# Layer 0 of a CIN tower: the squares as one fp32r pass over 128 rows, prepared by ScalarE

## The chip, the core and the metric

The kernel runs on one core of a Trainium2 chip. The metric is the device time of one execution in microseconds, the median over executions; the kernel before takes 513.59 us (median of 3, 512.73 to 515.25). One execution was also recorded by the hardware profiler.

## What is computed

A recommendation model looks up 32 embedding rows of 16 numbers for each of 512 samples. Three layers of a compressed interaction network (CIN) follow, then a small dense network. One CIN layer multiplies every field of the input by every row of the layer below, and mixes all products:

```python
z = (x0[:, :, None, :] * h[:, None, :, :]).reshape(B, F * G, E)
y = jax.nn.relu(jnp.einsum('oc,bce->boe', Ws[i], z) + bs[i][None, :, None])
# layers 0 and 1: half of y's 128 rows is kept, half is h of the next layer
```

In layer 0 h is x0 itself: 32 x 32 products, of which 496 pairs of different fields and 32 squares are distinct, since the weights of (a, b) and (b, a) can be added. Layers 1 and 2 have 32 x 64 = 2048 products each. The kept rows are summed over the 16 numbers of an embedding and go to the dense network: 272 to 512 to 256 to 1.

## The kernel before

**Chunks and tiles.** The 512 samples are cut into 16 chunks of 32. A chunk is 512 columns (32 samples by 16 numbers). Its 32 field rows are gathered by GpSimd (`look_up`, eight indirect DMAs into `emb`), stored to a scratch in HBM in nine half blocks of 16 rows (`BLOCKS`), and read back twice. `x_still` holds one tile in which each partition keeps one field (`STILL`, four DMAs of 32 rows). `x_rot` holds 16 tiles, in which partition p of tile t has scratch row p + t; it comes in two loads, tiles 0 to 5 (1536 KB) and tiles 6 to 15 (2560 KB).

**Layer 0** of a chunk is five tiles of products `x_rot[t] * near`, t = 0 to 4, where `near` is the still tile (copied by ScalarE into `x_near` in PSUM, `bring_near`, L632). VectorE makes tiles 0 to 3 in two instructions (L480, into the ring `prod`) and tile 4 in one, written over `x_still` (L486). TensorE multiplies each by its 128x128 weights in fp32 into `y[0]`, a bank of the PSUM tensor "side" (L717 and L721). Together the five tiles hold 640 products, of which 528 have weights; the rest have zeros. An fp32 matmul appears as two records in the trace. When layer 0 is done ScalarE writes relu of half of it as h for layer 1 (`hand_on`, L593) and keeps the other half (`keep`).

**Layers 1 and 2** have eight groups of two tiles each. VectorE makes a group's products (L500). "P" groups are multiplied in fp32 (L745). "S" and "D" groups are split: ScalarE rounds the product to fp32r (high, L624), a subtraction gives the rest (low), and TensorE adds three fp32r matmuls: high by high weights, low by high weights, high by low weights (L755, L756, L757). The subtraction is GpSimd's for "S" (low_S, L416) and VectorE's for "D" (low_D, L508). "S" groups pass through a ring of seven buffers, "D" groups through one.

**Steps.** Every engine has its own instruction stream; semaphores tie them. In step s, TensorE does layer 1 of chunk s (output "side"), layer 0 of chunk s + 1 (output "side"), and layer 2 of chunk s - 1 (output "y"). The names that the trace gives are coarse: `x_near` and h of layer 1 also lie in "side". Within a step GpSimd has four low_S, then the eight gathers of chunk s + 2, then three low_S. ScalarE takes the first three roundings of the next step ahead, then keeps the y output (L593 kept<-y), and goes on with the rest. There are 17 steps: 0 and 1 are written out, 2 to 10 run in a loop of three at a time, and the last six are written out. Step 0 has no layer 2 yet, and TensorE does layer 0 of chunk 1 after five of the eight groups of layer 1 (`L0_WITHIN`). Steps 14 to 16 gather nothing.

**Loads.** SyncE's queue is in order. For chunk c it waits for the gathers, stores (three DMAs), waits for the store, loads x_still, then the first part of x_rot once VectorE is done with that part of the buffer (three buffers), then the second part. In the start SyncE and ScalarE share the loads of chunk 0, and TensorE runs eight matmuls on unused data (`keep_warm`, L766) around chunk 0's layer 0.

## Time and profile before

| | |
|---|---|
| median of three executions | 513.59 us |
| the profiled execution | 512.9 us, of which the span of instructions is 511.1 us |
| TensorE matmul | 482.7 us busy (94%), 1632 records |
| VectorE | 439.0 us (86%) |
| GpSimd | 393.4 us (77%) |
| ScalarE | 274.5 us (54%) |
| chain that ended last | 86% TensorE, 4% GpSimd, 3% VectorE |
| granted TensorE clock, mean | 0.994 |

A share of busy time is a mean over the whole span. The chain is followed back from the last instruction, each time to what released it; an engine that arrives at the same moment as the last one does not show in it. Waits of the weight load (PEld) are listed apart from those of the matmul, since a weight load runs beside the matmul ahead of it.

### The profile page before, as it was taken

The page shows a single profiled execution, that of the slowest core. Times are in us where ns is not written, and L with a number is a line of the kernel's source. Part 1 is how long each engine was busy: PE and PEld are TensorE (multiplying, and loading weights), DVE is VectorE, ACT ScalarE, POOL GpSimd, SP SyncE. Part 2 cuts the span into 40 slices and gives each one's busy share as a digit, 9 for nine tenths or more (in the row PEclk, how much of TensorE's full clock was granted, in tenths as well). Part 3 has the DMA queues.
Part 4 walks back from the last instruction along what each step waited for, and adds up shares of the span by engine and source line. Part 5 has one row for each costly group of instructions (what it writes and reads, how often), then busy time and mean ns, then how long its engine had stood idle before and what let it go on. Part 6 is the DMA issues. An engine that isn't in the chain of part 4 may idle for free.

```text
span 511.1 us, 5457 instructions
## 1 busy us (share of the span) xinstructions
PE 482.7 (94%) x1632; PEld 304.8 (60%) x1632; DVE 439.0 (86%) x407; ACT 274.5 (54%) x315; POOL 393.4 (77%) x260
## 2 busy tenths in 40 slices
PE   0598899999999999999999999999999999999997
PEld 0135556666575656566665756565666657566656
DVE  0366998999999999999999999999999999996650
ACT  2043756474747566564747485665647474854431
POOL 6886688897988888888989888888889895573430
PEclk9999999999999999999999999999999999999997
DMA  6578717354271818072543618180725436110000
GB/s 225 159 276 331 306 61 269 111 187 189 67 310 29 348 28 344 10 282 94 193 183 99 276 47 329 28 341 18 279 94 198 180 122 252 62 53 0 1 1 0
DMA packets 24243, 81.56 MB, mean 160 GB/s; under 512 B 4961, under 2 KB 16865, under 8 KB 20130
## 3 DMA queue, kind: packets, MB, share of 16 engines
q1 hardware_dynamic: 19762, 80.01, 41.0%
q0 software_dynamic: 4096, 1.06, 2.1%
q10 hardware_dynamic: 368, 0.30, 0.2%
q8 instruction: 8, 0.13, 0.1%
q14 instruction: 9, 0.07, 0.0%
HBM read 76.62 MB, written 4.72 MB: 159 GB/s over the span
## 4 chain that ended last, share of the span: by engine, by line
PE 86%; POOL 4%; DVE 3%; DMA 2%; issue 2%; ACT 2%; ACTq 0%; DVEq 0%
PE y L745 16%; PE side L717 10%; PE side L745 9%; PE side L755 8%; PE side L757 8%; PE side L756 7%; PE y L755 7%; PE y L757 7%; PE y L756 7%; POOL emb L406 3%; PE side L721 3%; PE side L818 2%; POOL low_S L416 1%; DVE rough L500 1%; DMA x_still<-scratch 1%
## 5 line engine op out<-in xcount | busy, mean ns | idle before, releaser
L416 POOL TENSOR_TENSOR low_S<-rough,high_S 128x1024 fp32r<-128x1024 f32 x112 | 265.8, 2399 | 61.5 <-ACT high_S L624 61.2
L406 POOL DMA_INDIRECT emb<-in_tables,rows_sb x128 | 124.6, 973 | 36.7 <-issue 34.4
L624 ACT ACTIVATE high_S<-rough 128x1024 fp32r<-128x1024 f32 x112 | 118.4, 1058 | 53.6 <-DVE rough L500 52.7
L508 DVE TENSOR_TENSOR low_D<-rough_d,high_D 128x1024 fp32r<-128x1024 f32 x64 | 78.3, 1223 | 24.2 <-ACT high_D L624 23.7
L745 PE MATMUL y<-prod,wp_sb 128*128 128x512 f32 x200 | 94.0, 592 | 0.5 <-DVE prod L500 0.5
L500 DVE TENSOR_TENSOR rough<-x_rot,side 128x1024 f32<-128x1024 f32 x64 | 77.6, 1213 | 8.6 <-ACT side L593 8.6
L624 ACT ACTIVATE high_D<-rough_d 128x1024 fp32r<-128x1024 f32 x64 | 65.7, 1027 | 30.3 <-PE side L757 18.5
L593 ACT ACTIVATE kept<-side,cb_sb 64x512 f32<-64x512 f32 x31 | 21.2, 683 | 84.2 <-PE side L757 83.7
L755 PE MATMUL side<-high_S,w_high 128*128 128x512 f32 x120 | 58.9, 490 | 1.9 <-POOL low_S L416 1.8
L717 PE MATMUL side<-prod,w_sb 128*128 128x512 f32 x128 | 57.7, 593 | 2.9 <-DVE prod L480 2.9
L745 PEld LDWEIGHTS y<-prod,wp_sb 128*128 128x128 f32 x200 | 37.7, 189 | 35.6 <-issue 33.0
L500 DVE TENSOR_TENSOR rough<-x_rot,h 128x1024 f32<-128x1024 f32 x48 | 58.2, 1212 | 0.2
L500 DVE TENSOR_TENSOR prod<-x_rot,h 128x1024 f32<-128x1024 f32 x48 | 58.2, 1212 | 0.0
L745 PE MATMUL side<-prod,wp_sb 128*128 128x512 f32 x120 | 56.3, 591 | 0.0
L755 PE MATMUL y<-high_S,w_high 128*128 128x512 f32 x104 | 48.0, 462 | 1.5 <-POOL low_S L416 1.5
L757 PE MATMUL side<-high_S,w_low 128*128 128x512 f32 x120 | 47.1, 392 | 0.0
L756 PE MATMUL side<-low_S,w_high 128*128 128x512 f32 x120 | 46.8, 390 | 0.0
L717 PEld LDWEIGHTS side<-prod,w_sb 128*128 128x128 f32 x128 | 24.0, 189 | 28.5 <-issue 24.9
L757 PE MATMUL y<-high_S,w_low 128*128 128x512 f32 x104 | 40.9, 393 | 0.0
L756 PE MATMUL y<-low_S,w_high 128*128 128x512 f32 x104 | 40.5, 390 | 0.0
L755 PE MATMUL y<-high_D,w_high 128*128 128x512 f32 x68 | 39.7, 584 | 0.5 <-DVE low_D L508 0.5
L500 DVE TENSOR_TENSOR rough_d<-x_rot,side 128x1024 f32<-128x1024 f32 x32 | 39.1, 1223 | 0.0
(68 smaller groups left out, 651.7 us busy)
## 6 DMA issues: line engine op xcount, KB each, us to landing
x_rot<-scratch SPq DMA_DIRECT2D x15, 2560.0 KB, 12.0
x_rot<-scratch SPq DMA_DIRECT2D x15, 1536.0 KB, 6.2
x_still<-scratch SPq DMA_DIRECT2D x61, 64.0 KB, 1.8
scratch<-emb SPq DMA_DIRECT2D x16, 192.0 KB, 2.0
emb<-in_tables,rows_sb POOLq DMA_INDIRECT x128, 2.3
x_rot<-scratch SPq DMA_DIRECT2D x1, 2048.0 KB, 8.8
x_rot<-scratch SPq DMA_DIRECT2D x2, 768.0 KB, 5.4
x_rot<-in_w_split SPq DMA_DIRECT2D x1, 1408.0 KB, 8.7
```

Source lines behind the costliest of these rows:

```text
L406: nc.gpsimd.indirect_dma_start(out=emb[:, k, j, :], out_offset=None, in_=tables, in_offset=bass.IndirectOffsetOnAxis(ap=rows_sb[:, k, j:j ...
L416: nc.gpsimd.tensor_tensor(low["S"][:, at, :, :], rough[:, slot("rough S", k, layer, g), :, :], high["S"][:, at, :, :].bitcast(F32), ALU.su ...
L500: nc.vector.tensor_tensor(dst, x_rot[:, (k - layer) % SLOTS, GT * g:GT * g + GT, :], twice(h[layer][:, :]), ALU.mult).then_inc(s_made[laye ...
L508: nc.vector.tensor_tensor(low["D"][:, at, :, :], rough_d[:, :, :], high["D"][:, at, :, :].bitcast(F32), ALU.subtract).then_inc(s_low["D"][ ...
L593: return nc.scalar.activation(dst, bank(c, layer)[part, :], ACT.Relu, bias=cb_sb[part, layer:layer + 1])
L624: nc.scalar.activation(high[kind][:, slot(f"parts {kind}", k, layer, g), :, :], src, ACT.Copy).then_inc(s_high[layer], 1)
L717: mm = nc.tensor.matmul(y[0][:, :], w0_sb[:, GT * g + t, :], prod[:, slot("P", k - 1, -1, g), t, :], start=g == 0 and t == 0, stop=False)
L721: nc.tensor.matmul(y[0][:, :], w0_sb[:, T0, :], x_still[:, k % SLOTS, :], start=False, stop=True).then_inc(s_used[-1], 1)
L745: mm = nc.tensor.matmul(total, wp_sb[:, OF["P"].index((l, g)), t, :], prod[:, slot("P", k, l, g), t, :], start=start and t == 0, stop=stop ...
L755: nc.tensor.matmul(total, w_hi, hi, start=start and t == 0, stop=False)
L756: nc.tensor.matmul(total, w_hi, lo, start=False, stop=False)
L757: mm = nc.tensor.matmul(total, w_lo, hi, start=False, stop=stop and t == GT - 1)
```

## The change

Layer 0 now takes the pairs of different fields from four tiles, t = 0 to 3, and the 32 squares apart. For this the nine half blocks of the scratch have another order (`BLOCKS`), the windows start at scratch row 1 (`ROW_0`), and the still tile is put together from eight pieces of 16 rows, so `load_still` issues eight DMAs per chunk, of 32 KB each. In the start ScalarE issues six and SyncE two, where it was three and one. The stores stay three per chunk.

Tile 15 holds each field several times. ScalarE squares this tile into `x_near` (L675) and rounds it to fp32r into `sq_parts` (L677). On 32 of the 128 rows VectorE replaces the rounded square by the rest (`square_low`, L511). With weights of which some rows hold the high and some the low part (`w_sq`, made once at the start), one fp32r matmul adds high by high, low by high and high by low (L770). The square is made by ScalarE after the roundings of layer 1, and needs the second part of the chunk's x_rot (`s_x[k][1]`), both product instructions of that chunk's layer 0, and the previous chunk's pass. `square_low` stands after the second product of layer 2 on VectorE.

```diff
-BLOCKS = [0, 1, 1, 0, 1, 0, 0, 1, 0]
+BLOCKS = [0, 0, 0, 0, 1, 1, 1, 1, 0]
-STILL = [0, 39, 0, 40]
+ROW_0 = 1
+STILL = [0, 57, 121, 69, 4, 8, 73, 69]
+LOW, HIGH, SECOND = slice(F, 2 * F), slice(3 * F, 4 * F), (slice(0, F), slice(2 * F, 3 * F))
...
-        def load_still(eng, c, k, quarters=range(Q)):
+        def load_still(eng, c, k, groups=range(len(STILL))):
-            for q in quarters:
-                eng.dma_start(x_still[F * q:F * q + F, k, :],
-                              scratch[c, STILL[q]:STILL[q] + F, :]).then_inc(s_still[k], 16)
+            for q in groups:
+                eng.dma_start(x_still[HALF * q:HALF * q + HALF, k, :],
+                              scratch[c, STILL[q]:STILL[q] + HALF, :]).then_inc(s_still[k], 16)
...
-            load_still(sp, 0, 0, [Q - 1])
-            load(0, 0, GT, T0 + 1, s_start[1])
+            load_still(sp, 0, 0, BY_SP)
+            load(0, 0, GT, T0, s_start[1])
+            load(0, 0, T - 1, T, s_square)
...
-            load(0, 0, T0 + 1, PART_0, s_x[0][0])
-            load(0, 0, PART_0, T, s_x[0][1])
+            load(0, 0, T0, PART_0, s_x[0][0])
+            load(0, 0, PART_0, T - 1, s_x[0][1])
...
+            dve.wait_ge(s_wsqHigh, 1)
+            for rows in SECOND:
+                nc.vector.tensor_tensor(w_sq[rows, :], w0t_sb[rows, T0, :], w_sq[rows, :].bitcast(F32),
+                                        ALU.subtract).then_inc(s_wsq, 1)
...
-                nc.vector.tensor_tensor(x_still[:, k, :], x_rot[:, k, T0, :], near, ALU.mult).then_inc(s_made0, 1)
+            def square_low(c):
+                dve.wait_ge(s_sqHigh, c + 1)
+                nc.vector.tensor_tensor(sq_parts[LOW, :], x_near[LOW, :], sq_parts[LOW, :].bitcast(F32),
+                                        ALU.subtract).then_inc(s_sqLow, 1)
...
                 if edge == 0:
+                    square_low(1)
                     return
...
+                    if g == SQUARE_AFTER and (edge is None or s + 1 < CHUNKS):
+                        square_low(s + 1)
...
             def bring_near(c, i, k):
-                act.wait_ge(s_still[k], 16 * Q * (i + 1))
-                act.wait_ge(s_made0, NG0 * c)
+                act.wait_ge(s_still[k], 16 * len(STILL) * (i + 1))
+                act.wait_ge(s_sqLow, c)
                 nc.scalar.activation(x_near[:, :], x_still[:, k, :], ACT.Copy).then_inc(s_near, 1)
+            def square(c, i, k):
+                if isinstance(c, int) and c == 0:
+                    act.wait_ge(s_square, 16)
+                else:
+                    act.wait_ge(s_x[k][1], 16 * (i + 1))
+                    act.wait_ge(s_made0, NG0 * (c + 1))
+                    act.wait_ge(s_used[-1], USES0 * c)
+                nc.scalar.activation(x_near[:, :], x_rot[:, k, T - 1, :], ACT.Square).then_inc(s_squared, 1)
+                act.wait_ge(s_squared, c + 1)
+                nc.scalar.activation(sq_parts[:, :], x_near[:, :], ACT.Copy).then_inc(s_sqHigh, 1)
...
+                if edge is None or s + 1 < CHUNKS:
+                    square(s + 1, i + (k + 1) // SLOTS, (k + 1) % SLOTS)
                 if edge == 0:
                     layer0(1, False)
                     return
...
-                pe.wait_ge(s_made0, NG0 * (c + 1))
-                nc.tensor.matmul(y[0][:, :], w0_sb[:, T0, :], x_still[:, k % SLOTS, :],
-                                 start=False, stop=True).then_inc(s_used[-1], 1)
+                pe.wait_ge(s_sqLow, c + 1)
+                nc.tensor.matmul(y[0][:, :], w_sq[:, :], sq_parts[:, :], start=False, stop=True).then_inc(s_used[-1], 1)
```

ScalarE in step 0, from the last rounding of layer 1 to the hand-on of chunk 1's layer 0. Before ("side" is `x_near` in the second row and h in the third and fourth):

```order
L624 ACTIVATE high_D<-rough_d 128x1024 [waits s_made1,s_used1]
L632 ACTIVATE side<-x_still 128x512 [waits s_made0,s_still1]
L593 ACTIVATE side<-side,cb_sb 64x512 [waits s_made1,s_used0]
L593 ACTIVATE side<-side,cb_sb 64x512
L624 ACTIVATE high_S<-rough 128x1024 [waits s_made1] x2
```

The same place now:

```order
L656 ACTIVATE high_D<-rough_d 128x1024 [waits s_made1,s_used1]
L664 ACTIVATE side<-x_still 128x512 [waits s_sqLow,s_still1]
L675 ACTIVATE side<-x_rot 128x512 [waits s_used0,s_made0,s_x11]
L677 ACTIVATE sq_parts<-side 128x512 [waits s_squared]
L625 ACTIVATE side<-side,cb_sb 64x512 [waits s_made1,s_used0]
L625 ACTIVATE side<-side,cb_sb 64x512
```

Two instructions stand between the copy of the still tile and the hand-on, and the first of them waits for `s_x11`, the second part of chunk 1's x_rot. In the steady steps the same two stand between the copy of the still tile and the kept half of layer 1.

SyncE's queue for chunk 1, from the store to the two loads of x_rot. Before:

```order
L309 DMA scratch<-emb 128x3x128 [waits s_gather1]
L309 DMA scratch<-emb 64x2x128
L309 DMA scratch<-emb 64x128
L301 DMA x_still<-scratch 32x512 [waits s_store]
L301 DMA x_still<-scratch 32x512 x3
L329 DMA x_rot<-scratch 128x3072
```

The same place now:

```order
L327 DMA scratch<-emb 64x4x128 [waits s_gather1]
L327 DMA scratch<-emb 64x4x128
L327 DMA scratch<-emb 64x128
L319 DMA x_still<-scratch 16x512 [waits s_store]
L319 DMA x_still<-scratch 16x512 x7
L349 DMA x_rot<-scratch 128x3072
L349 DMA x_rot<-scratch 128x5120
```

Four more DMAs stand ahead of the two loads of x_rot; the loads themselves are as they were.

## Rows read from the trace of the kernel before

**Rows 1.** Which engine waited for whom, 92 to 428 us: us in total, times, longest.
```profile
DVE low_D L508 <- ACT high_D L624: 13.4, 24, 0.7
...
PEld y L755 <- POOL low_S L416: 2.3, 12, 0.2
```

**Rows 2.** Costliest groups by shape: busy us, mean ns of one, idle before.
```profile
L551 DVE TENSOR_TENSOR dense_split<-x_rot,dense_split 32x512 fp32r<-32x512 f32 x1 | 1.3, 1260 | 0.0
...
L551 DVE TENSOR_TENSOR top1d_split<-x_rot,top1d_split 32x512 fp32r<-32x512 f32 x1 | 0.7, 684 | 0.0
```

**Rows 3.** The chain that ended last, 225 to 256 us: start, us, what.
```profile
238.21 3.43 PE side L717 x8
241.64 0.86 PE side L721 x2
...
244.44 0.23 PE y L756
```

**Rows 4.** GpSimd's timeline: start, us, instructions, idle before.
```profile
228.26 4.78 POOL L416 TENSOR_TENSOR low_S<-rough,high_S 128x1024 fp32r<-128x1024 f32 x2 [1.00 <-ACT high_S L624]
...
233.17 0.95 POOL L406 DMA_INDIRECT emb<-in_tables,rows_sb  x1
...
242.90 2.40 POOL L416 TENSOR_TENSOR low_S<-rough,high_S 128x1024 fp32r<-128x1024 f32 x1
...
436.57 4.76 POOL L416 TENSOR_TENSOR low_S<-rough,high_S 128x1024 fp32r<-128x1024 f32 x2 [7.05 <-ACT high_S L624]
```

**Rows 5.** TensorE's timeline: y ends at 226.35 and again at 254.42.
```profile
226.35 1.02 PE L745 MATMUL side<-prod,wp_sb 128*128 128x512 f32 x2
...
245.35 0.19 PEld L755 LDWEIGHTS y<-high_S,w_high 128*128 128x128 f32 x1 [0.19 <-POOL low_S L416]
...
254.42 1.02 PE L745 MATMUL side<-prod,wp_sb 128*128 128x512 f32 x2
```

**Rows 6.** ScalarE's timeline, 226 to 240 us.
```profile
226.55 0.69 ACT L593 ACTIVATE kept<-y,cb_sb 128x512 f32<-128x512 f32 x1 [0.27 <-PE y L757]
...
232.17 0.60 ACT L632 ACTIVATE side<-x_still 128x512 f32<-128x512 f32 x1
238.24 0.68 ACT L593 ACTIVATE kept<-side,cb_sb 64x512 f32<-64x512 f32 x1 [5.47 <-PE side L757]
```

**Rows 7.** VectorE's timeline, the fifth product of layer 0 to the D product.
```profile
235.58 0.68 DVE L486 TENSOR_TENSOR x_still<-x_rot,side 128x512 f32<-128x512 f32 x1
...
238.44 1.22 DVE L500 TENSOR_TENSOR rough_d<-x_rot,h 128x1024 f32<-128x1024 f32 x1
```

**Rows 8.** SyncE's DMA issues of one step, and two landings (KB, us to landing).
```profile
247.78 1.83 SPq L301 DMA_DIRECT2D x_still<-scratch  x4
249.81 0.95 SPq L329 DMA_DIRECT2D x_rot<-scratch  x2
...
x_rot<-scratch SPq DMA_DIRECT2D x1, 2560.0 KB, 11.4
...
x_rot<-scratch SPq DMA_DIRECT2D x1, 2560.0 KB, 12.5
```

**Rows 9.** The chain that ended last, 17 to 80 us.
```profile
48.08 0.87 PE side L721 x2
...
48.98 0.65 ACT side L593
...
76.87 0.50 PE y L755
```

**Rows 10.** SyncE's issues for chunk 1, and the second load's landing.
```profile
34.88 1.73 SPq L301 DMA_DIRECT2D x_still<-scratch  x4
36.65 0.90 SPq L329 DMA_DIRECT2D x_rot<-scratch  x2
...
x_rot<-scratch SPq DMA_DIRECT2D x1, 2560.0 KB, 12.1
```

**Rows 11.** TensorE's timeline, its first eight records.
```profile
17.45 6.67 PE L766 MATMUL side<-wp_sb,w_sb 128*128 128x512 f32 x8 [17.45 <-DMA scratch<-emb]
```

More of the change, by code:

```diff
@@ L54 @@
 HALF = F // 2
-BLOCKS = [0, 1, 1, 0, 1, 0, 0, 1, 0]
+BLOCKS = [0, 0, 0, 0, 1, 1, 1, 1, 0]
 ROWS = HALF * len(BLOCKS)
 FIELD = [HALF * BLOCKS[row // HALF] + row % HALF for row in range(ROWS)]
-assert all({*FIELD[p:p + T], *FIELD[p + G:p + G + T]} == {*range(F)} for p in range(G))
-STILL = [0, 39, 0, 40]
+ROW_0 = 1
+assert all({*FIELD[ROW_0 + p:ROW_0 + p + T], *FIELD[ROW_0 + p + G:ROW_0 + p + G + T]} == {*range(F)} for p in range(G))
+STILL = [0, 57, 121, 69, 4, 8, 73, 69]
+LOW, HIGH, SECOND = slice(F, 2 * F), slice(3 * F, 4 * F), (slice(0, F), slice(2 * F, 3 * F))
+SQUARES = [FIELD[ROW_0 + p + T - 1] for p in range(P)]
+assert sorted(SQUARES[LOW]) == sorted(SQUARES[HIGH]) == [*range(F)]
+assert sorted(SQUARES[q.start + n] for q in SECOND for n in range(HALF)) == [*range(F)]
 GT = 2
 NG = T // GT
-NG0 = T0 // GT + 1
+NG0 = T0 // GT
+USES0 = NG0 + 1
 KINDS = ["SPSDSSDP", "SPDSPSDP"]
@@ L180, in dlrm_tower @@
         low = {"S": low_s, "D": sb("low_D", [P, RING["parts D"], GT, C], F32R)}
-        w0_sb = sb("w0_sb", [P, T0 + 1, O])
+        w0_sb = sb("w0_sb", [P, T0, O])
+        w_sq = sb("w_sq", [P, O], F32R)
+        sq_parts = sb("sq_parts", [P, C], F32R)
         wp_sb = sb("wp_sb", [P, len(OF["P"]), GT, O])
@@ L244, in dlrm_tower @@
         s_near = sem("s_near")
+        s_sqHigh = sem("s_sqHigh")
+        s_sqLow = sem("s_sqLow")
+        s_square = sem("s_square")
+        s_squared = sem("s_squared")
+        s_wsqHigh = sem("s_wsqHigh")
+        s_wsq = sem("s_wsq")
         s_h = [sem("s_h0"), sem("s_h1")]
@@ L286, in stored, with windows @@
             return 16 * STORES * (c + 1)
-        def windows(c, row, tiles):
-            v = scratch[c, row:row + 1, :]
+        def windows(c, tile, tiles):
+            v = scratch[c, ROW_0 + tile:ROW_0 + tile + 1, :]
             return bass.AP(v.tensor, v.offset, [[C, P], [1, tiles * C]])
@@ L470, in layer0 @@
                     dve.wait_ge(s_x[k][0], loads(i, k))
-                for g in range(NG0 - 1):
+                for g in range(NG0):
                     if first:
                         dve.wait_ge(s_start[g], 16)
-                        dve.wait_ge(s_still[0], 16 * Q)
+                        dve.wait_ge(s_still[0], 16 * len(STILL))
                     last = last_user("P", c - 1, k - 1, edge, -1, g)
@@ L570, in _ @@
             assert KINDS[0][-1] != "D" and KINDS[1][-1] != "D"
+            SQUARE_AFTER = 1
             layer0(0, 0, 0, -1)
+            square_low(0)
             over_steps(dve, step)
@@ L584, in _ @@
                                  ACT.Copy).then_inc(s_whigh, 1)
+            nc.scalar.activation(w_sq[:, :], w0t_sb[:, T0, :], ACT.Copy).then_inc(s_wsqHigh, 1)
             act.wait_ge(s_gather[0], 16 * JC)
@@ L588, in _ @@
             act.wait_ge(s_store, stored(0))
-            load_still(act, 0, 0, range(Q - 1))
+            load_still(act, 0, 0, range(BY_SP.start))
             act.wait_ge(s_cb, 16)
@@ L698, in _ @@
             LAYER0_AFTER = 3
+            square(0, 0, 0)
             layer0(0, True)
@@ L712, in layer0 @@
                     pe.wait_ge(s_kept[0], c)
-                for g in range(NG0 - 1):
+                for g in range(NG0):
                     pe.wait_ge(s_made0, NG0 * c + g + 1)
@@ L851, in _ @@
             pe.wait_ge(s_wp, 16)
+            pe.wait_ge(s_wsq, 2)
             pe.wait_ge(s_store, stored(0))
@@ L874 @@
     field = np.array(FIELD)
-    f12 = field[p[:, None] + np.arange(T)[None, :]]
+    f12 = field[ROW_0 + p[:, None] + np.arange(T)[None, :]]
     pair12 = f12 * G + (p % G)[:, None]
-    r0 = field[np.array(STILL)[p // F] + p % F][:, None] + 0 * f12[:, :T0 + 1]
-    f0 = f12[:, :T0 + 1]
+    f0 = f12[:, :T0]
+    r0 = field[np.array(STILL)[p // HALF] + p % HALF][:, None] + 0 * f0
     lower, upper = np.minimum(r0, f0), np.maximum(r0, f0)
-    pairs, first = np.unique(lower * F + upper, return_index=True)
-    assert len(pairs) == F * (F + 1) // 2
-    none = np.full(r0.size, F * F)
-    at_a, at_b = none.copy(), none.copy()
-    at_a[first] = pairs
-    at_b[first] = np.where((lower == upper).ravel()[first], F * F, (upper * F + lower).ravel()[first])
+    pairs, first = np.unique(np.where(lower < upper, lower * F + upper, F * F), return_index=True)
+    assert len(pairs) == F * (F - 1) // 2 + (pairs[-1] == F * F)
+    pairs, first = pairs[:F * (F - 1) // 2], first[:F * (F - 1) // 2]
+    at_a, at_b = np.full((P, T0), F * F), np.full((P, T0), F * F)
+    at_a.ravel()[first] = pairs
+    at_b.ravel()[first] = pairs % F * F + pairs // F
+    squares = np.array([f * F + f for f in SQUARES])
+    for rows in SECOND:
+        squares[rows.start + HALF:rows.stop] = F * F
+    at_b = np.concatenate([at_b, squares[:, None]], axis=1)
     w0 = np.concatenate([a["L0_rec_W0"].T, np.zeros((1, O), np.float32)])
```

23 lines of the change are left out of this document (11 added, 12 removed).

## The prediction

> **What bounds the kernel now.** I read the page first, then the waits of the steady steps, the chain that ended last, the timelines of one step on each engine, and at last the chain through the first 80 us. The page seems plain: TensorE is busy for 94% of the span, and the chain of waits is TensorE for 86%. In a steady step the chain is nothing else: the eight records of four fp32 products take 3.43 us, the two records of the fifth 0.86 us (0.43 each), and one fp32r matmul takes 0.23 us [rows 3]. On that view the step is bound by TensorE, and every matmul taken off shortens it.
>
> The waits say something more. In the twelve steps from 92 to 428 us TensorE's weight load of a "y" group waits twelve times, once a step, for GpSimd's low_S [rows 1]. It is only 0.19 us, and nearly all of it hides behind the matmul before it. But it is a wait, so GpSimd arrives exactly when TensorE does. Follow it round one step [rows 4, 5, 6]:
> TensorE ends y at 226.35. ScalarE's kept follows at 226.55 and then one high_S, and GpSimd starts two low_S at 228.26 (1.91 after the end of y). At 233.17 it starts eight gathers (4.91), at 242.90 the next low_S (9.73), whose first is done when the weight load goes at 245.35 (2.45). TensorE then has no further wait and ends y at 254.42 (9.07). The sum is 1.91 + 4.91 + 9.73 + 2.45 + 9.07 = 28.07 us, and the period is 254.42 - 226.35 = 28.07 us. So two loops have one length: all of TensorE's work, and GpSimd's loop, which goes through TensorE only from y's first split group to y's end. Layer 0 does not lie on the second.
>
> **The change part by part.**
>
> *Layer 0 on TensorE.* One fp32 product (2 x 0.43 = 0.86 us) becomes one fp32r pass (0.23): 0.63 us less per chunk, 16 chunks, 10.1 us [rows 3]. The matmuls around it are back to back with either kind, so no cost of switching is added. Where it counts: in the twelve steady steps nothing, since TensorE arrives 0.63 us earlier and waits that much longer at the same weight load. In step 1 nothing either (TensorE already idles for low_S ahead of 76.87 [rows 9]). In step 14 GpSimd has no gathers left and idles 7.05 us before its low_S [rows 4], so the 0.63 us are gained: **-0.6**. Chunks 0 and 1 come below.
>
> *VectorE.* The 128x512 product (0.68 us) goes, a 32x512 subtraction comes; the nearest row, the same kind on 32x512, takes 0.68 us (another of that form 1.26) [rows 2, 7]. Nothing, bounds -0.1 to +0.6 us a step, and VectorE idles 13.4/12 = 1.1 us a step for high_D [rows 1], which covers it.
>
> *ScalarE.* Square and Copy, 128x512 each: 0.60 us by the copy of x_still [rows 6], with the wait between them 1.25 us. In a steady step they stand ahead of kept, before which ScalarE idles 5.47 us [rows 6]. Square needs both products (235.58 [rows 7]) and is then done by 236.85, ahead of kept at 238.24. Nothing, if its data is there.
>
> *Its data, in a steady step.* The square reads tile 15, which comes with the second load of the chunk (2560 KB). That was not wanted before the next step, and now is one chunk ahead. SyncE issues it after x_still's loads, four before (1.83 us), eight now of half the size: **+1.83 us** of issue ahead of both x_rot loads [rows 8]. The second issue of the pair starts at 250.4 and lands 11.4 us later at 261.8 (12.5 in the step before it: 262.9); with 1.83 more, 263.6 to 264.7. The products end at 235.58 + 28.07 = 263.65. So Square waits 0 to 1.1 us, its parts are ready at 264.9 to 266.0, and VectorE asks for them after two products of layer 2, where the D product starts now, less the fifth product's 0.60: 238.44 - 0.60 + 28.07 = 265.9 [rows 7]. A stall of 0.1 us at most, inside the 1.1 us of idle time; kept is wanted at 266.3. I take 0.
>
> *The same data in step 0.* Here there is no such lead. SyncE issues chunk 1's four x_still loads at 34.88, its x_rot loads at 36.65 and 37.1, and the second lands 12.1 us later, at 49.2 [rows 10]. TensorE is done with chunk 1's layer 0 at 48.95, and ScalarE hands on at 48.98 [rows 9]. Now the hand-on waits for TensorE's pass, that for square_low, that for Square, and Square for this load: 49.2 + 4 x 0.43 = 50.95 landed; + 1.25 for Square and Copy = 52.2; + 0.7 for square_low = 52.9; + 0.5 for the exposed weight load and the pass, + 0.2 to ScalarE = 53.6. That is **+4.6 us**. Queued behind Square on ScalarE is this very hand-on, behind TensorE's pass three groups of chunk 0. Everything to 76.87 hangs on the hand-on: the chain goes from it through VectorE and ScalarE to GpSimd's low_S, the gathers, and the y group at 76.87, where the steady loop begins [rows 9]. So nothing gives it back. Bounds: +2.9 if the extra issues cost nothing, +6.5 if the start is also late (next).
>
> *The start.* Chunk 0's x_still comes in eight pieces, six on ScalarE's queue instead of three; the first product now goes when the last lands. Against up to 1.1 us of delay stand 0.63 us less TensorE: -0.6 to +0.5 to ScalarE's first hand-on. The load of chunk 1 hangs on its gathers and not on this, so it moves the end by less still. 0.
>
> *The clock.* TensorE would idle for some 5.5 us in step 0 (end of the four products to 53.4). In the opening, after 17.45 us without work, eight records took 6.67 us, 0.83 each where the same form takes 0.43 later [rows 3, 11]: the lower of its levels, 1.2 against 2.4 GHz. If it falls here too, the pass costs 0.2 us more, and the 4.5 us of groups behind it up to 9: they would end by 62.5, where ScalarE wants them by 61.3. I take **+0.2**, bounds 0 and +1.3.
> The Trainium skill, "TensorE: Matmul & The Clock Gate", Part 1 (the HAM clock gate), calls the halved clock the default that activity releases and idleness brings back. By it the pass and the groups behind it run at half rate; that is the upper of these two bounds.
>
> *Weights.* w_sq adds a 128x128 copy and two 32x128 subtractions before 17.4 us, while all wait for the store. 0.
>
> **The sum.** 4.6 + 0.2 - 0.6 = +4.2 us. On the profiled execution's 512.9 us (span 511.1) that is 517.1; this execution lies 0.7 under the median of 513.59, so I forecast 517.5 us.
>
> **The rivals.**
> *A, TensorE is the bound.* For it: the chain and the 94%. Then 15 chunks give 0.63 each, -9.5, with +4.8 in step 0: 512.9 - 4.7 = 508.2. Against it: the twelve waits, and a loop that sums to the period to the hundredth.
> *B, not slower: step 0's load is in time.* If the square's data landed by 46.5 us, Square, square_low and the pass would fit before 48.95 and nothing but -0.6 remained: 512.3. For it: SyncE's chain starts with a gather that fights the loads of chunk 0, and these have new sizes; half of the delay gone would give 515. Against it: it needs 4.5 us earlier with 1.7 us more to issue.
> *C, slower in every step.* If the 2560 KB land more than 1.2 us later than reckoned, VectorE's stall exceeds its 1.1 us of idle time and delays low_D, and so TensorE; ScalarE stands still ahead of kept besides. One us per step beyond that point is 12 us: 529. For it: margins of tenths. Against: the stretch from issue to landing was 11.4 to 12.5 us in the steps I read.
>
> **How the numbers follow.** My forecast 0.75, A 0.06, B 0.10, C 0.09. Its own range, from the bounds, is 515 to 520. To leave out no more than 2 in 10 the whole range takes in B's better half and stops short of A: 512.5 to 520.8. Half a per cent, 2.6 us, is what a measurement can tell here. Slower than 516.2: nine tenths of my case and C, 0.76. Within: B and the rest of mine, 0.17. Faster: A, 0.07.
>
> **What would show it.** In the profile after: the period of a steady step still 28.07 us, with TensorE's weight load of that y group waiting for low_S about 0.8 us instead of 0.19, and TensorE idle some 0.6 us a step; the single fp32r pass 0.23 us behind four products of 3.43. ScalarE's first Square of the loop's kind waiting for x_rot's DMA at about 51 us, and its hand-on at 53.6 instead of 48.98; the y group of 76.87 at about 81.5. A period of 27.4 us would prove me wrong and A right; a hand-on near 49 us would be B; a period above 28.2 with square_low waiting for ScalarE would be C. A later or faster x_rot load in step 0 would shift the time within my range.

## The result, and the profile of the changed kernel

The changed kernel took **519.08 us** (median of 4 runs, 516.84 to 519.63), the kernel before 513.16 in the same comparison (4 runs, 511.40 to 515.25). The ratio is 1.0106, with a 95% interval of 1.0069 to 1.0143: slower by about 5.9 us. The forecast was 517.5.

The profiled execution of the changed kernel took 516.84 us (span 515.0, granted clock 0.988), only 3.9 above before's profiled 512.9. The two traces show the medians' difference up to their last ten microseconds, and lose it there. ScalarE's last kept starts at 501.56 before and at 507.25 after, 5.7 us later. The stretch behind it took 9.5 us before and 7.75 after. In before's profiled execution the clock had fallen there, and one group of small matmuls ran at half rate:

```profile
504.00:506.00 2.00, 1.53 (x9) 1.40 (x8) 0.00 (x0) 0.38 (x1) 0.00 (x0) 0.69 0.00 0
506.00:511.00 5.00, 2.74 (x15) 2.29 (x14) 0.49 (x2) 0.31 (x1) 0.00 (x0) 0.50 0.00 0
```

```profile
504.60 3.55 PE L818 MATMUL side<-x_rot 128*128 128x64 f32 x16 [0.47 <-ACT x_rot L704]
```

This is before: two stretches near the end first (busy time of TensorE, its weight load, VectorE, ScalarE, GpSimd, then the granted clock, here 0.69 and 0.50), then one row of TensorE's timeline. After, the same sixteen matmuls:

```profile
510.28 2.00 PE L866 MATMUL side<-x_rot 128*128 128x64 f32 x16 [0.47 <-ACT x_rot L752]
```

So 3.9 us is what two single executions differ by, and 5.7 us is what the work ahead of the tail lost. In the fourteen traces of this study the stretch behind the last kept took 7.75 to 9.5 us, whatever the kernel; before and after stand at the two ends of that range.

**The page.** The chain that ended last, by engine and by line, after:

```profile
PE 478.6 (93%) x1616; PEld 300.8 (58%) x1616; DVE 443.5 (86%) x409; ACT 293.0 (57%) x348; POOL 394.1 (77%) x260
...
POOL 41%; PE 23%; issue 16%; DMA 13%; SPq 3%; ACT 2%; DVE 1%; POOLq 0%; ACTq 0%
POOL low_S L437 21%; POOL emb L427 21%; PE y L793 6%; DMA emb<-in_tables,rows_sb 5%; DMA scratch<-emb 4%; PE y L803 3%; PE y L805 3%; PE y L804 3%; DMA x_rot<-scratch 2%; SPq L327 2%; PE side L866 2%; PE side L793 1%; PE side L803 1%; PE side L805 1%; PE side L804 1%
```

TensorE is still busy 93% of the span, yet the chain has gone from 86% TensorE to 41% GpSimd, with low_S and the gathers alike at 21%. That is the second loop of [rows 4], which now stands alone.

**The steady steps.** Waits of after, 92 to 432 us (total, times, longest), against [rows 1]:

```profile
ACT side L675 <- DMA x_rot<-scratch: 47.0, 12, 4.6
...
PEld y L803 <- POOL low_S L437: 8.9, 12, 0.8
...
DVE low_D L534 <- ACT high_D L656: 5.5, 12, 0.7
...
PE y L803 <- POOL low_S L437: 3.7, 12, 0.4
DVE sq_parts L511 <- ACT sq_parts L677: 3.5, 6, 0.7
```

The weight load of the y group waits 8.9/12 = 0.74 us a step where it waited 0.19, and TensorE itself now idles 0.3 (3.7/12), half of the 0.6 that the forecast named. The gain of layer 0 went into this wait. One step of TensorE:

```profile
244.16 3.59 PE L765 MATMUL side<-prod,w_sb 128*128 128x512 f32 x8
247.19 0.79 PE L770 MATMUL side<-sq_parts,w_sq 128*128 128x512 f32 x1
247.82 1.88 PE L793 MATMUL y<-prod,wp_sb 128*128 128x512 f32 x4
...
251.49 0.50 PE L803 MATMUL y<-high_S,w_high 128*128 128x512 f32 x1 [0.25 <-POOL low_S L437]
```

Records overlap, so the starts count: the next group begins 247.82 - 244.16 = 3.66 us after layer 0 began, where the fp32 form took 3.43 + 0.86 = 4.29 [rows 3]. TensorE is 0.63 us quicker and loses it at 251.49. The period, read at ScalarE's kept of y:

```profile
204.57 0.69 ACT L625 ACTIVATE kept<-y,cb_sb 128x512 f32<-128x512 f32 x1
...
429.34 0.69 ACT L625 ACTIVATE kept<-y,cb_sb 128x512 f32<-128x512 f32 x1 [0.35 <-PE y L805]
```

(429.34 - 204.57) / 8 = 28.10 us, before 28.07.

**Step 0.** The chain of after, 32 to 66 us, against [rows 9, 10]:

```profile
32.26 0.61 SPq L327
...
33.57 2.51 DMA scratch<-emb
36.10 0.33 SPq L319
...
40.18 12.22 DMA x_rot<-scratch
52.42 0.61 ACT side L675
53.05 0.60 ACT sq_parts L677
53.68 0.69 DVE sq_parts L511
...
54.42 0.51 PE side L770
54.96 0.65 ACT side L625
```

It is the chain of the forecast, link by link: x_still's eight issues, the x_rot load with tile 15, Square, Copy, square_low, the pass, the hand-on. The hand-on comes at 54.96 instead of 48.98, 6.0 us later. ScalarE's kept of chunk 0's y follows 9.0 us behind it in both kernels (57.98 before, 63.96 after). I use that instant below as a mark, called kept y(0).

### The profile page after: what moved, and what is told of

Same layout as the page of the kernel before. It is cut to its first block, busy times and chain, and to the rows that moved or that the text cites. A ratio compares the mean times of both kernels' runs of the same rounds, so it can differ in the third digit from the quotient of the medians.

```text
span 515.0 us, 5664 instructions
## 1 busy us (share of the span) xinstructions
PE 478.6 (93%) x1616; PEld 300.8 (58%) x1616; DVE 443.5 (86%) x409; ACT 293.0 (57%) x348; POOL 394.1 (77%) x260
## 4 chain that ended last, share of the span: by engine, by line
POOL 41%; PE 23%; issue 16%; DMA 13%; SPq 3%; ACT 2%; DVE 1%; POOLq 0%; ACTq 0%
POOL low_S L437 21%; POOL emb L427 21%; PE y L793 6%; DMA emb<-in_tables,rows_sb 5%; DMA scratch<-emb 4%; PE y L803 3%; PE y L805 3%; PE y L804 3%; DMA x_rot<-scratch 2%; SPq L327 2%; PE side L866 2%; PE side L793 1%; PE side L803 1%; PE side L805 1%; PE side L804 1%
## 5 line engine op out<-in xcount | busy, mean ns | idle before, releaser
L765 PE MATMUL side<-prod,w_sb 128*128 128x512 f32 x128 | 60.2, 615 | 7.2 <-DVE prod L505 7.2
L793 PE MATMUL side<-prod,wp_sb 128*128 128x512 f32 x120 | 57.9, 606 | 0.0
L675 ACT ACTIVATE side<-x_rot 128x512 f32<-128x512 f32 x16 | 9.6, 602 | 75.7 <-DMA x_rot<-scratch 75.7
L526 DVE TENSOR_TENSOR rough_d<-x_rot,h 128x1024 f32<-128x1024 f32 x32 | 39.2, 1225 | 0.4
```

Of the source, the lines that this page charges most:

```text
L526: nc.vector.tensor_tensor(dst, x_rot[:, (k - layer) % SLOTS, GT * g:GT * g + GT, :], twice(h[layer][:, :]), ALU.mult).then_inc(s_made[laye ...
L765: mm = nc.tensor.matmul(y[0][:, :], w0_sb[:, GT * g + t, :], prod[:, slot("P", k - 1, -1, g), t, :], start=g == 0 and t == 0, stop=False)
L793: mm = nc.tensor.matmul(total, wp_sb[:, OF["P"].index((l, g)), t, :], prod[:, slot("P", k, l, g), t, :], start=start and t == 0, stop=stop ...
```

## The experiments

All ran against the kernel before, which measured 514.20, 512.53 and 513.23 us in the three batches; so I compare ratios. 1% is 5.1 us. One warning on single traces: executions differ by themselves, those of the kernel before by 5 us (511.37 to 516.68 in one batch), and part of that is the start: in the traces of e1 and e2, whose edits lie elsewhere or hardly touch it, kept y(0) is at 59.66 and 60.50 instead of 57.98.

TensorE's timeline shows why. These are its eight records for chunk 0's layer 0, before, in e1 and in after:

```profile
25.53 3.70 PE L717 MATMUL side<-prod,w_sb 128*128 128x512 f32 x8 [1.41 <-DVE prod L480]
```

```profile
26.98 5.40 PE L720 MATMUL side<-prod,w_sb 128*128 128x512 f32 x8 [2.73 <-DVE prod L480]
```

```profile
26.48 3.70 PE L765 MATMUL side<-prod,w_sb 128*128 128x512 f32 x8 [3.02 <-DVE prod L505]
```

In e1 the granted clock falls to 0.50 there, and the first hand-on comes at 32.48 instead of 30.19. In e2 it falls in step 0 instead, where chunk 1's eight records take 5.37 us. Of the fourteen traces only that of before has no such fall in either place, so its 57.98 is an early mark: a mark in one trace is good to some 2 us, and the ratio decides.

### Is TensorE or GpSimd the bound of a steady step?

**e1_no_fifth**, the kernel before without layer 0's fifth product (that tile is missing from what it computes):

```diff
-                nc.tensor.matmul(y[0][:, :], w0_sb[:, T0, :], x_still[:, k % SLOTS, :],
-                                 start=False, stop=True).then_inc(s_used[-1], 1)
...
```

What the cut leaves out closes the sum with the fourth tile, which still waits for all of VectorE's products.

> The kernel before, whose TensorE leaves out the fifth tile of layer 0 (its products are still made; their part of layer 0 is missing from the output). 0.86 us less TensorE work per chunk and nothing else. Theory (GpSimd's loop has the same length as TensorE's work): the step stays at 28.05 to 28.07 us, the weight load of y's first split group waits about 0.9 us longer for low_S, and only steps 0 and 14 gain: 513.2 - 1.7 = 511.5 us. Rival (TensorE is the bound): 16 x 0.86 = 13.7 us less, 499.4 us, a step of 27.2 us.

Measured 512.31 us, ratio 0.9974 (0.9950 to 0.9998). The period stays 28.06 to 28.10, only step 14 shrinks (28.03 to 27.20). Waits of this kernel, 120 to 400 us:

```profile
PEld y L755 <- POOL low_S L416: 10.4, 10, 1.1
```

0.86 us a step taken off TensorE comes back as 1.04 us of waiting for low_S, 0.19 of which were there before.

**e2_gather_first**, the kernel before with one of GpSimd's eight gathers of a step put ahead of its third low_S, so that fewer stand in front of the one TensorE waits for:

```diff
                         take_low(s, k, 0, g)
+                        if ahead and g == s_groups[1]:
+                            look_up(k2, range(FIRST))
                 if ahead:
-                    look_up(k2)
+                    look_up(k2, range(FIRST, JC))
```

> The kernel before, with the first of GpSimd's eight gathers moved ahead of the third low_S of a step, into the 1.0 us in which GpSimd waits for ScalarE. GpSimd's loop gets shorter by 1.0 us, TensorE's work stays. Theory (both loops bind): the step goes from 28.07 to 28.04 us at best, the same time within 0.5 us, 512.8; the wait of the weight load for low_S disappears. Rival (GpSimd alone is the bound, and TensorE's 94% are slack): 1 us a step less, 501 us. If gathers disturb more than they fill, slower than 514.

Measured 511.35 us, ratio 0.9959 (0.9936 to 0.9983): by the ratio the fastest kernel of the study that computes everything. It gains 2.1 us where at most 0.5 was expected. The wait for low_S is gone from the steady steps, and the period is 28.03, TensorE's own work. The trace shows only 0.04 us a step less, so most of the 0.4% is not seen there; that profiled execution (513.50) lies 2 us above the kernel's median and I leave the rest open.

**e3_both**, the edits of e1 and e2 together (the fifth tile missing again):

> Both edits of the two runs before: no fifth tile on TensorE (that part of layer 0 is missing from the output), and one gather early. Theory (two loops of one length): now both are shorter and the gain comes: TensorE 27.2 us a step, GpSimd's loop 27.1, VectorE's busy time 27.0: a step of 27.2 to 27.4, so 12 x (0.7 to 0.9) + 1.7 = 10 to 12.5 us less than before, 501 to 503 us. Rival (a third engine, VectorE with its waits, binds as well): a step above 27.6 us, above 506. Rival (TensorE alone was the bound): as the first run, with no difference between the two.

Measured 503.44 us, ratio 0.9811 (0.9778 to 0.9844). Two starts of its kept y, twelve steps apart:

```profile
85.75 0.69 ACT L596 ACTIVATE kept<-y,cb_sb 128x512 f32<-128x512 f32 x1 [0.34 <-PE y L760]
...
415.73 0.69 ACT L596 ACTIVATE kept<-y,cb_sb 128x512 f32<-128x512 f32 x1 [0.34 <-PE y L760]
```

(415.73 - 85.75) / 12 = 27.50 us. Neither edit alone moves the period by more than 0.04; together they take 0.57. That is what two loops of one length do, and it settles the forecast's first step. The period stays 0.3 above step 14's 27.20, which is TensorE's work alone: the steps alternate between some 27.2 and 27.7 us, and the weight load still waits 5.3 us for low_S over the twelve (before 2.3). What sets that alternation is open.

**e4_after_gather_first**, the changed kernel with e2's edit:

> The kernel after, with one gather early. Theory: GpSimd's loop goes to 27.1 us, TensorE's work is 27.4 us, VectorE has 27.0 us busy and stalls 0.6 us for the square's data (it lands late): a step of 27.4 to 27.7 us instead of 28.1, so 5 to 8 us less than after, 511 to 514 us; TensorE no longer waits for low_S at y's first split group. Rival (the square's data or ScalarE's two more instructions bind by now): the step stays above 28.0 us, 518 to 519 us.

Measured 513.47 us, ratio 1.0006 (0.9981 to 1.0031), 1% below the changed kernel. Its mean period is 27.81 (91.15 to 424.88 in twelve steps), 0.1 above the expected band. So the change does save TensorE time, and it is paid out once GpSimd's loop is shorter; but kept y(0) still stands at 64.19. The loss of step 0 eats what the steps then give. (Here the clock fell at chunk 0 and not in step 0, and the hand-on comes at 54.79 against 54.96 all the same: the late load decides it.)

### What does step 0 cost, and through which wait?

**e5_before_eight**, the kernel before with x_still in eight loads of half the size, nothing else (for chunk 0, six on ScalarE's queue and two on SyncE's):

```diff
-            for q in quarters:
-                eng.dma_start(x_still[F * q:F * q + F, k, :],
-                              scratch[c, STILL[q]:STILL[q] + F, :]).then_inc(s_still[k], 16)
+            for q in groups:
+                row = STILL[q // 2] + HALF * (q % 2)
+                eng.dma_start(x_still[HALF * q:HALF * q + HALF, k, :],
+                              scratch[c, row:row + HALF, :]).then_inc(s_still[k], 16)
```

> The kernel before with its x_still loads in eight DMAs of 16 rows instead of four of 32, nothing else. It measures what the extra issues cost alone. Theory: a steady step does not change (28.07 us); in step 0 both x_rot loads of chunk 1 go out 1.7 to 2.5 us later, VectorE's products of layer 0 start at about 46 us instead of 43.06, and TensorE idles 4.2 us before them. With the clock at its upper level the hand-on comes at 51.9 instead of 48.98 (+2.9 us, 516.5); if the clock falls in that idle stretch, at 54 (+5, 519). Rival (the loss of step 0 is the square's wait for its data alone): no change, 513.5.

Measured 517.50 us, ratio 1.0091 (1.0062 to 1.0120): +5 us, nearly the whole loss of the change, without any square. That looked like a proof that the square's data wait is innocent. It is not, as this kernel's trace shows (TensorE and VectorE, then ScalarE):

```profile
25.98 5.40 PE L718 MATMUL side<-prod,w_sb 128*128 128x512 f32 x8 [3.45 <-DVE prod L481]
...
45.29 2.35 DVE L481 TENSOR_TENSOR prod<-x_rot,side 128x1024 f32<-128x1024 f32 x2
```

```profile
32.34 1.33 ACT L594 ACTIVATE side<-side,cb_sb 64x512 f32<-64x512 f32 x2 [17.82 <-PE side L722]
...
51.23 1.33 ACT L594 ACTIVATE side<-side,cb_sb 64x512 f32<-64x512 f32 x2 [6.56 <-PE side L722]
...
61.37 0.60 ACT L633 ACTIVATE side<-x_still 128x512 f32<-128x512 f32 x1 [3.04 <-DMA x_still<-scratch]
...
63.24 0.68 ACT L594 ACTIVATE kept<-y,cb_sb 64x512 f32<-64x512 f32 x1
```

The hand-on of step 0 is 2.25 us late (48.98 to 51.23). Two things come late by that much, and this trace does not part them: part 0 of chunk 1 is issued at 38.90 instead of 36.65, and the first hand-on is at 32.34 instead of 30.19, mostly because the clock fell at chunk 0 (5.40 us against 3.70). VectorE goes over to chunk 1's products at 45.29 without idle time, so it had other work until then. The other 3.04 us are a second wait: the last of chunk 2's eight x_still loads is issued at 58.33 and lands at 61.35, and ScalarE's copy of them stands in its queue ahead of the hand-on h. In the changed kernel this copy runs at 62.09 without that wait, because the hand-on there is already late. The two kernels lose the same time in different places.

**e10_eight_near_later**, e5 with that copy behind the hand-on:

```diff
-if n == (len(groups) - 1 if edge == 0 else NEAR_AFTER) and
+if n == (len(groups) - 1 if edge == 0 else NEAR_AFTER + (edge == 1)) and
```

> The kernel of e5_before_eight with the one edit on ScalarE: the copy of chunk 2's x_still behind the first hand-on of layer 1. Theory (of the 5.0 us that eight DMAs cost the kernel before, 2.25 are the later part 0 of step 0, and 3.04 are ScalarE's wait for chunk 2's x_still, which stands in its queue ahead of the hand-on): hand-on of step 0 still at 51.2 us, kept y(0) at 60.2 instead of 63.24, time 517.5 - 3.0 = 514.5 us. Rival (the products of layer 0 need that copy and only move the wait to VectorE, or TensorE is the one that is late): time 517.5 us.

Measured 515.80 us, ratio 1.0041 (1.0017 to 1.0064), 0.5% or 2.6 us below e5. Its ScalarE:

```profile
59.03 1.33 ACT L594 ACTIVATE h<-y,cb_sb 64x512 f32<-64x512 f32 x2
60.38 0.68 ACT L594 ACTIVATE kept<-y,cb_sb 64x512 f32<-64x512 f32 x1
...
62.17 0.60 ACT L633 ACTIVATE side<-x_still 128x512 f32<-128x512 f32 x1
```

The theory holds for the copy: it was not needed earlier. What stays of eight loads is 0.4%, about 2 us. I expected it to be the later part 0; the trace cannot say so, as the clock fell at chunk 0 here too (5.20 us for the eight records) and the first hand-on came at 32.92.

**e6_tile15_early**, the changed kernel with tile 15 in a load of its own, between the two x_rot loads of a chunk:

```diff
-                load(c, k, PART, T, s_x[k][1])
+                load(c, k, T - 1, T, s_sq[k])
+                load(c, k, PART, T - 1, s_x[k][1])
...
```

> The kernel after, in which tile 15 of each chunk comes by a load of its own (256 KB) between the two x_rot loads, with a semaphore of its own for the square. Theory: the square no longer waits in steady steps, but these stay at 28.07 us since GpSimd's loop sets them; in step 0 the data is there by 47 us, so the hand-on follows VectorE's products (46.0 to 48.4) by Square, Copy, square_low and the pass: 51.3 instead of 54.96, 3.7 us less; 515.5 us. Rival (the data is not what step 0 waits for): no change, 519.

Measured 516.69 us, ratio 1.0083 (1.0058 to 1.0109). The data wait is gone: Square starts at 47.98 instead of 52.42, square_low at 49.24. But the hand-on moves only from 54.96 to 53.64, since TensorE has taken its place. Its timeline, and a stretch of it with the granted clock third from the end:

```profile
46.91 6.47 PE L766 MATMUL side<-prod,w_sb 128*128 128x512 f32 x8 [4.02 <-DVE prod L508]
```

```profile
46.00:48.00 2.00, 1.09 (x2) 0.61 (x3) 1.89 (x2) 0.02 (x1) 1.16 (x2) 0.50 1.00 425
```

After 4.02 us without work the clock is at 0.50, 1.2 of 2.4 GHz, and eight records take 6.47 us that take 3.67 before, where TensorE had idled 1.49 us. The changed kernel has the same in its own trace, hidden behind the data wait:

```profile
46.03 2.35 DVE L505 TENSOR_TENSOR prod<-x_rot,side 128x1024 f32<-128x1024 f32 x2 [2.64 <-DMA x_rot<-scratch]
...
47.40 6.21 PE L765 MATMUL side<-prod,w_sb 128*128 128x512 f32 x8 [4.22 <-DVE prod L505]
```

**e7_tile15_gather**, e6 with e2's edit:

> The kernel after, with tile 15 by its own early load and one gather moved ahead of the third low_S. Theory: both gains add: 3.7 us in step 0, and no stall of VectorE for the square, so a step of 27.4 us (TensorE's own work) instead of 28.1 on twelve steps: 519 - 3.7 - 8 = 507 us. Rival (VectorE's 27.0 us busy and its waits bind): a step of 27.7, 511 us.

Measured 511.65 us, ratio 0.9984 (0.9960 to 1.0007). The period is 27.68 (89.98 to 422.19 in twelve steps), the rival's and not the expected 27.4. It is 0.13 below e4, where Square still waits for the late load; but two of e4's twelve steps (28.43 and 28.12) make up 0.10 of that, and e8 below, whose tile 15 is early too, has one of 28.33, so the 0.13 is not shown to be the late tile's price. kept y(0) is at 63.05. Against before's trace the twelve steps give 12 x 0.39 = 4.7 us, step 1 gives 1.2 (26.93 against 28.17), steps 14 and 15 together 0.6, and step 0 takes 5.1 back. That leaves 1.4 us in the traces and 0.8 by the ratio, which its interval does not tell from nothing.

**e9_warm_step0**, e7 with unused products ahead of layer 0 in step 0, to keep TensorE's clock up, and e10's edit:

```diff
+            WARM_STEP_0 = 8
...
-                    layer(0, 0, 0, 0, lambda: layer0(1, 1, False), L0_WITHIN)
+                    layer(0, 0, 0, 0, lambda: (keep_warm(WARM_STEP_0, y[1]), layer0(1, 1, False)), L0_WITHIN)
```

> The kernel of e7_tile15_gather with two edits in steps 0 and 1: TensorE computes eight unused products into the idle second sum ahead of layer 0 of chunk 1, and ScalarE's copy of chunk 2's x_still comes behind the first hand-on of layer 1 instead of ahead of it. Theory (behind the data wait of step 0 stands TensorE's clock, which fell in the 4.14 us without work ahead of L769): the eight products of layer 0 take 3.7 us instead of 6.33, the hand-on is at about 51.1 us instead of 54.04, kept y(0) at about 60.1 instead of 63.05, and the time is 511.65 - 2.9 = 508.7 us. Rival (only the data counts, the lower rate is hidden or comes whatever TensorE does before): hand-on 54.0, time 511.7 us.

Measured 512.69 us, ratio 0.9983 (0.9954 to 1.0012): no better than e7, by the number the rival's. TensorE's timeline says why:

```profile
44.16 7.03 PE L819 MATMUL side<-wp_sb,w_sb 128*128 128x512 f32 x16
51.02 3.60 PE L769 MATMUL side<-prod,w_sb 128*128 128x512 f32 x8
```

The clock stays at 1.00 and the eight records take 3.60 us instead of 6.33, as the theory has it. But I had mis-sized my own tool: each unused product is two records of 0.43, so eight are 7.03 us and not 3.5. VectorE starts its products at 45.33, and TensorE could have followed 1.37 us later, as it does in e6 and e7; it starts at 51.02, 4.3 us after that. Four fillers would end near 47.7, and layer 0 would then hand on 54.89 - 51.02 = 3.87 us after its start, near 51.5. That is an estimate; it was not run.

### Fewer loads for x_still

**e8_six_pieces**, e7 with x_still in six loads, two of them double with a stride between their halves:

```diff
+        PIECES = [[(0, 2)], [(2, 1), (3, 1)], [(4, 2)], [(6, 1), (7, 1)]]
...
-                eng.dma_start(x_still[HALF * q:HALF * q + HALF, k, :],
-                              scratch[c, STILL[q]:STILL[q] + HALF, :]).then_inc(s_still[k], 16)
+                for first, n in PIECES[q]:
+                    v = scratch[c, STILL[first]:STILL[first] + 1, :]
+                    step = (STILL[first + 1] - STILL[first]) * C if n == 2 else HALF * C
+                    eng.dma_start(x_still[HALF * first:HALF * (first + n), k, :],
+                                  bass.AP(v.tensor, v.offset, [[step, n], [C, HALF], [1, C]])).then_inc(s_still[k], 16)
...
```

> As the run before, and x_still of each chunk in six DMAs instead of eight (two pairs of pieces whose rows ascend go as one). Theory: 0.87 us less of SyncE's issue ahead of chunk 1's x_rot loads, so that much earlier in step 0 and nothing in the steady steps: 506 us. Rival (issue time in step 0 is hidden): the same as the run before.

Measured 515.68 us (515.16 to 521.37), ratio 1.0071 (1.0039 to 1.0102): slower than e7, against the expectation. The profiled execution is its slowest, 521.37, and shows a start some 3 us late. GpSimd and VectorE in it:

```profile
12.05 3.84 POOL L435 DMA_INDIRECT emb<-in_tables,rows_sb  x1 [0.30 <-issue]
```

```profile
11.98 3.09 DVE L488 TENSOR_TENSOR w_low<-x_rot,w_high 128x2816 fp32r<-128x2816 f32 x1 [6.35 <-ACT w_high L625]
```

Chunk 0's last gather is issued in 3.84 us instead of 0.94, and ends at 15.89, just after VectorE's weight subtractions (15.65).

**e11_six_then_low**, e8 with VectorE waiting for chunk 0's gathers first:

```diff
+            dve.wait_ge(s_gather[0], 16 * JC)
             dve.wait_ge(s_whigh, 1)
```

> The kernel of e8_six_pieces with one wait more: VectorE begins w_low only when chunk 0's eight gathers have landed. Theory (in e8 the eighth gather was issued in 3.84 us instead of 0.94 since VectorE's w_low and w_sq ran beside it, and the whole start came 3 us late): no gather of chunk 0 above 1.1 us, the first store at about 14.4 us instead of 17.20, and the time of e7 less the 0.9 us that two DMAs of x_still save in step 0: 510.8 us (510 to 512). Rival (the late start has another cause, as the six DMAs' own shape): 515.7 us.

Measured 515.56 us, ratio 1.0040 (1.0021 to 1.0059). The place behaves as expected: chunk 0's gathers take 0.94 us each, the first store goes at 14.51, and the long gather (3.50 us, at 14.93) is now chunk 1's, as in e7. The time does not: of the 4.9 us expected 1.6 came, and the intervals of e8 and e11 overlap. The theory explains the profiled execution of e8, not its median. The chain and ScalarE show another loss:

```profile
60.34 4.55 DMA x_still<-scratch
```

```profile
64.91 0.60 ACT L676 ACTIVATE side<-x_still 128x512 f32<-128x512 f32 x1 [3.33 <-DMA x_still<-scratch]
```

The wait of e5 is back: from the last issue for chunk 2 to the landing go 4.55 us, where in e7 each of the eight loads landed 1.7 to 1.8 us after its issue and the copy did not wait. kept y(0) is at 66.78 instead of e7's 63.05. e8 has the wait too (3.01 us at 68.70). Six loads do not shorten the issue as reckoned either: they take 3.31 us against 3.58 for eight.

**e12_all**, e11 with the two edits of e9:

> The edits of e9 and of e11 together. If both theories hold and add up: 510.8 - 2.9 = 507.9 us, with kept y(0) at about 59.5 us. If the eight unused products are now too many for the shorter wait they delay layer 0 by up to 1 us: 508.9 us. If neither holds: 515.7 us.

Measured 513.76 us, ratio 1.0014 (0.9994 to 1.0034), 0.26% or 1.3 us below e11. The wait for x_still is gone (ScalarE hands on h at 64.02 and copies x_still at 67.16). The unused products again take 7.03 us from 46.16 on and push the hand-on from 54.47 to 56.89. So 2.4 us more ahead of the hand-on stand against 3.8 less behind it (kept y(0) at 65.37, e11 66.78), 1.4 in all. The 507.9 expected falls for the two reasons already told: e11's base was 4.8 too low, and the filler was twice too long.

Of the twelve expectations those of e1, e3 and e4 held in the main and those of e5 and e10 in part; e2 gained more than expected, e6 and e7 got less than half of what was expected in step 0, and e8, e9, e11 and e12 missed.

## Why the prediction was right, and where its steps were off

The forecast was 517.5 us with 512.5 to 520.8 around it; the time was 519.08. As a difference, +4.2 was forecast and +5.9 measured. (The profiled 512.9 plus 4.2 and the 0.7 by which it lay under the median is 517.8; the 517.5 drops 0.3 without a reason given.)

**The steady step: right.** Forecast no gain, a period of 28.07, and a wait of about 0.8 us for low_S; measured 28.10 and 0.74. e1, e2 and e3 show the cause apart from the change. One argument of the forecast was empty: its "loop that sums to the period to the hundredth" adds up the gaps between instants that follow one another from one end of y to the next, and any such instants sum to the period. The twelve waits were the evidence, and e3 settles it. Rival A fell: with TensorE as the only bound, e1 would have been some 12 us faster (14 steps of 0.86).

**Step 14: nearly right.** Forecast -0.6, measured 28.03 to 27.56, -0.5.

**The square's data in the steady steps: right.** I had +1.83 us for four more x_still issues. SyncE in two steps of after:

```profile
254.12 4.80 SPq L319 DMA_DIRECT2D x_still<-scratch  x8
...
282.14 3.81 SPq L319 DMA_DIRECT2D x_still<-scratch  x8
```

Nine of the twelve steps have 3.81 or 3.82, which against 1.83 [rows 8] is +2.0; the other three have 4.10, 4.22 and 4.80, the last with one issue of 1.30. Square waits 3.9 us a step for x_rot (47.0/12). Of these, 2.9 would go on waiting for VectorE's products in any case, as they do in e6, where the tile is early and the period the same. So the load is late by some 1.0 us, at the upper end of the 0 to 1.1 forecast, and VectorE waits 0.6 in six of twelve steps for the square's parts, where 0.1 was forecast. That stayed inside VectorE's idle time, which fell from 13.4 to 5.5 us for high_D over the twelve steps. Rival C's margin was thin, but the period did not pass it.

**Step 0: the mechanism right, the term mis-sized.** Forecast +4.6 with the hand-on at 53.6; measured +6.0 at 54.96. Square, square_low and the pass took what was reckoned (52.42 to 54.96 is 2.54; forecast 50.95 to 53.6, 2.65). The step that failed is the landing, "49.2 + 4 x 0.43 = 50.95": it was 52.40. I had the issues start where they started before. But chunk 1's store was issued at 32.26 instead of 31.40, and from its issue to its landing went 3.84 us instead of 3.48, so x_still's issues began at 36.10 instead of 34.88, 1.2 us later. I had bounded a late start (the +6.5) and then taken 0, with the remark that chunk 1's load hangs on its gathers and not on chunk 0's. It does, and it was the gathers that came later. GpSimd's long gather of the start, before and after:

```profile
15.05 2.77 POOL L406 DMA_INDIRECT emb<-in_tables,rows_sb  x1 [0.30 <-issue]
```

```profile
13.63 3.88 POOL L427 DMA_INDIRECT emb<-in_tables,rows_sb  x1 [0.27 <-POOL rows_sb L421]
```

It is the second gather of chunk 1 before and the first after, so the last one starts at 25.30 instead of 24.37, 0.93 us later. Whether that belongs to the change or to the execution is open: e10, without any square, has 3.84 at the first, and e6 and e7, with it, 3.10 and 2.88 at the second.

**What I did not see: the same delay reaches part 0.** The x_rot load of layer 0's first products is behind the same eight issues. It is issued at 39.71 instead of 36.65 [rows 10], and VectorE's products start at 46.03 instead of 43.06. The timelines of VectorE and TensorE of before, to set beside the two rows of after under e6:

```profile
43.06 2.34 DVE L480 TENSOR_TENSOR prod<-x_rot,side 128x1024 f32<-128x1024 f32 x2
...
44.41 3.67 PE L717 MATMUL side<-prod,w_sb 128*128 128x512 f32 x8 [1.49 <-DVE prod L480]
```

So the wait for the square was not alone: had it been absent, part 0 and then TensorE at half clock would have kept most of the loss, which is e6 (1.3 us gained at the hand-on, where 3.7 were expected). Rival B, load in time and nothing lost, was wrong for that reason also: its "512.3" is not what e6 gives.

**The clock: right in direction, wrong in place.** I expected it to fall between layer 0's products and the pass, and took +0.2. It fell before the products, in 4.22 us of idle time, and made them 6.21 us instead of 3.67. In the changed kernel that cost nothing more, as the data wait covers it (the products end at 53.6 with the pass at 54.42). The Trainium skill, "TensorE: Matmul & The Clock Gate", Part 1 (the HAM clock gate), calls the halved clock the default that idleness brings back; e6 and e9 agree, at 6.47 and 3.60 us for the same eight records. The row that the forecast read the lower level from, 6.67 us in the opening [rows 11], is a weaker witness: the granted clock reads 1.00 there, from 18 to 24 us.

**The sum.** +6.0 in step 0, +0.3 over the steady steps, -0.5 in step 14 and -0.15 in step 15 (30.61 to 30.46) make +5.7 ahead of the tail. Forecast 4.6 + 0.2 - 0.6 = +4.2. The 1.5 us between them are mostly the landing, 1.45. That +5.7 comes so close to the medians' +5.9 is in part luck: before's trace has the earliest start and the slowest tail of all fourteen.

## What to carry to other kernels

Take an engine off a loop only after adding up the other loops: where two have one length, either cut alone gives 0.04 us a step at most (e1, e2) and both together give 0.57 (e3). A wait of 0.19 us that comes back in every step is the sign of it; that the parts of a step add up to the step is none. Where a change splits a load in two, walk down the issuing queue past it and price everything behind it in the prologue, where no lead hides it: here x_rot's part 0, its second part, and the copy that stood ahead of a hand-on it had nothing to do with (e10). And a wait that an experiment removes may uncover another of nearly its length (data wait, then TensorE's clock in e6), so two kernels that lose equal times (after and e5) need not lose them in one place; read the idle rows before saying so. A mark in one trace also carries that execution's luck, here whether TensorE's clock fell in the opening.

## What the runs showed of the hardware

- The issue of a GpSimd gather, 0.94 us else, took 2.73 to 3.88 us in thirteen of the fourteen traces where it met VectorE's 3.09 us subtraction of the weights (2.88 in e7, 3.50 in e11, 3.84 in e8), and 1.92 us before where it met the product x_rot by x_still (24.37). Both inputs of these lie in SBUF. In the loop the gathers stayed at 0.94 to 0.96 us beside VectorE's products and low_D, each of which reads one input (side, h, rough_d) from PSUM. The Trainium skill, "SBUF — State Buffer", section "SBUF: two separate sides", has a VectorE operation with two SBUF inputs hold a port pair which a GpSimd operation that reads SBUF then waits for. The trace agrees in both kinds of pair; the gather reads its row numbers from `rows_sb`, in SBUF.
- SyncE's loads of 32 KB took 0.45 us each to issue in the straight part (3.57 for eight) and 0.48 in most steps of the loop (3.81), with single issues of 1.30 (after, 254 to 259 us) and 1.64 us (e5, chunk 2). A load of two strided halves took 0.68 us to issue in e11.
- TensorE's eight records in step 0 took 6.2 to 6.5 us behind a gap of 4.0 to 4.2 us without work (after, e6, e7), 5.1 to 5.4 behind one of 2.5 to 3.0 (e2, e3, e8, e11), and 3.67 or 3.68 behind one of 1.5 to 2.1 (before, e1, e4, e5, e10). For chunk 0's eight records the gap does not tell so much: 3.70 us behind 1.41 to 3.05 us (before, e2, after, e6, e7), but 5.40 behind 2.08 (e9) and 2.73 (e1). The granted clock was 1.00 where the eight took about 3.7 us, and fell to 0.50, 1.2 of 2.4 GHz, where they took over 5. The last stretch of before's own profiled execution ran at half clock and that of after at full, worth 1.8 us between two single executions.
